# A state-space layer's skip term on TensorE, its gate from PSUM, and a softplus in three wide operations

## The diff under test

The skip weights D become KI diagonal matrices, made once by GpSimd; TensorE multiplies the activations by them into the same PSUM sums, ahead of the last-but-one accumulation of each half. The gate is then one product from PSUM per block in place of two operations. The second half's softplus keeps its four exponential steps, but its two VectorE operations in steps 10 to 13, its logarithm and its last addition are each done once over all four blocks, the two VectorE operations in step 13. Its scratch (late_e) becomes four blocks wide and takes the place of the convolution's matrices.

```diff
+        late_e = taps_flat.rearrange("p (k t) -> p k t", k=KI)
-        late_e = [take(TH), take(TH)]
+        skips = arena[:, rows_at + T:rows_at + T + KI * P].rearrange("p (k n) -> p k n", k=KI)
...
             nc.gpsimd.memset(xd_rows[BC:2 * BC, :], 1.0).then_inc(ones_row, 1)
+            pool.wait_ge(ones_row, 1)
+            nc.gpsimd.tensor_tensor(skips[:, :, :], ident[:, :].unsqueeze(1).broadcast_to([P, KI, P]),
+                                    cols[:, COLS["skip"][0]:COLS["skip"][1]].unsqueeze(2).broadcast_to([P, KI, P]),
+                                    ALU.mult).then_inc(skips_ready, 1)
...
                 if h and n == 0:
-                    pe.wait_ge(y_part, h * KI)
+                    pe.wait_ge(ym_ready, h * KI)
...
+            def skip_term(h):
+
+                pe.wait_ge(skips_ready, 1)
+                for k in range(KI):
+                    nc.tensor.matmul(ps[:, 4 + k, :], skips[:, k, :], xa[:, k, h * TH:(h + 1) * TH], start=False, stop=False)
...
                 if i:
                     accumulate(i - 1)
+                if i % NS == NS - 1:
+                    skip_term(i // NS)
...
             def late_exp(k):
-                e = late_e[k % 2]
+                e = late_e[:, k, :]
                 act.wait_ge(dtp_ready, KI + k + 1)
-                if k >= 2:
-                    act.wait_ge(sp_d_used, k - 1)
...
+            def late_ln():
+                act.wait_ge(sp_d_used, 1)
+                nc.scalar.activation(late_w, late_w, ACT.Ln).then_inc(sp_ln, 1)
...
                 if i == 13:
-                    softplus_ln(1, late_w, late_w)
+                    late_ln()
...
-            def late_softplus(k):
-
-                t = slice(TH, T)
-                dve.wait_ge(sp_w_ready, KI + k + 1)
-                link(nc.vector.scalar_tensor_tensor(out=late_e[k % 2], in0=late_w[:, k, :], scalar=-1.0, in1=late_e[k % 2],
-                                                    op0=ALU.add, op1=ALU.subtract))
-                nc.vector.tensor_tensor(dt_[:, k, t], dt_[:, k, t], late_e[k % 2], ALU.subtract).then_inc(sp_d_used, 1)
+            def late_softplus():
+
+                dve.wait_ge(sp_w_ready, NH * KI)
+                link(nc.vector.scalar_tensor_tensor(out=late_e, in0=late_w, scalar=-1.0, in1=late_e, op0=ALU.add, op1=ALU.subtract))
+                nc.vector.tensor_tensor(dt_[:, :, TH:T], dt_[:, :, TH:T], late_e, ALU.subtract).then_inc(sp_d_used, 1)
 
             def late_dt():
-                dve.wait_ge(sp_d_used, KI)
-                for k in range(KI):
-                    dve.wait_ge(sp_ln, KI + k + 1)
-                    nc.vector.tensor_tensor(dt_[:, k, TH:T], dt_[:, k, TH:T], late_w[:, k, :], ALU.add).then_inc(dt_done, 1)
+                dve.wait_ge(sp_d_used, 1)
+                dve.wait_ge(sp_ln, KI + 1)
+                nc.vector.tensor_tensor(dt_[:, :, TH:T], dt_[:, :, TH:T], late_w, ALU.add).then_inc(dt_done, KI)
...
-                        nc.vector.scalar_tensor_tensor(out=dtx[:, k, t], in0=xa[:, k, t], scalar=cc("skip", k),
-                                                       in1=ps[:, 4 + k, :], op0=ALU.mult, op1=ALU.add).then_inc(y_part, 1)
...
-                        nc.vector.tensor_tensor(dtx[:, k - 1, t], dtx[:, k - 1, t], sz[:, k - 1, t], ALU.mult).then_inc(ym_ready, 1)
+                    nc.vector.tensor_tensor(dtx[:, k, t], ps[:, 4 + k, :], sz[:, k, t], ALU.mult).then_inc(ym_ready, 1)
...
-                    if k == 1 and 0 <= i - 10 < KI:
-                        late_softplus(i - 10)
+                    if k == 1 and i == 13:
+                        late_softplus()
```

More of the change, by code:

```diff
@@ L251, in build @@
         w_dt = take(DI)
-        taps = take(KI * TAPS * P).rearrange("p (k j n) -> p k j n", k=KI, j=TAPS)
+        taps_flat = take(KI * TAPS * P)
+        taps = taps_flat.rearrange("p (k j n) -> p k j n", k=KI, j=TAPS)
+        late_e = taps_flat.rearrange("p (k t) -> p k t", k=KI)
         at[0] = 0
         early_b = take(2 * TH).rearrange("p (b t) -> p b t", b=2)
-        late_e = [take(TH), take(TH)]
         assert at[0] <= SHARED * (KD * 2 * EI + 2 * D)
@@ L268, in build @@
         assert rows_at + T <= at[0]
-        r_p = take(NT * E).rearrange("p (t e) -> p t e", t=NT)
         chosen = take(TOP * NT * E).rearrange("p (c t e) -> p c t e", c=TOP, t=NT)
         chosen_any = take_b(NT * E)
+        skips = arena[:, rows_at + T:rows_at + T + KI * P].rearrange("p (k n) -> p k n", k=KI)
+        assert rows_at + T + KI * P <= at[0] <= 2 * KD * FF
+        r_p = take(NT * E).rearrange("p (t e) -> p t e", t=NT)
         r_q = take(TOP * NT * E).rearrange("p (c t e) -> p c t e", c=TOP, t=NT)
@@ L430, in build @@
         y_last = sem("y_last")
-        y_part = sem("y_part")
+        skips_ready = sem("skips_ready")
         ym_ready = sem("ym_ready")
@@ L994, in mamba_out @@
                     pe.wait_ge(z_ready, NH * KI)
-                if tt >= TPH:
-                    pe.wait_ge(y_part, KI + 2)
                 for k in range(KI):
@@ L1276, in late_exp, with softplus_ln @@
                 nc.scalar.activation(late_w[:, k, :], e, ACT.Copy, bias=1.0).then_inc(sp_w_ready, 1)
-            def softplus_ln(h, l, w):
+            def softplus_ln():
                 for k in range(KI):
[L1280 to L1283, removed]
+                    act.wait_ge(sp_w_ready, k + 1)
+                    nc.scalar.activation(sp_l[:, k, :], sp_w[:, k, :], ACT.Ln).then_inc(sp_ln, 1)
+            def late_ln():
+                act.wait_ge(sp_d_used, 1)
+                nc.scalar.activation(late_w, late_w, ACT.Ln).then_inc(sp_ln, 1)
             def spread_c(i):
@@ L1306, in _ @@
                     softplus_exp(k - 1)
-            softplus_ln(0, sp_l, sp_w)
+            softplus_ln()
             def store_rows(h):
@@ L1671, in gate_y @@
                 dve.wait_ge(dBx_ready, 2 * (h + 1) * NS)
[L1672 to L1678, removed]
-                        nc.vector.scalar_tensor_tensor(out=dtx[:, k, t], in0=xa[:, k, t], scalar=cc("skip", k),
-                                                       in1=ps[:, 4 + k, :], op0=ALU.mult, op1=ALU.add).then_inc(y_part, 1)
[L1681 to L1684, removed]
-                        nc.vector.tensor_tensor(dtx[:, k - 1, t], dtx[:, k - 1, t], sz[:, k - 1, t], ALU.mult).then_inc(ym_ready, 1)
+                for k in range(KI):
+                    if h:
+                        dve.wait_ge(y_last, k + 1)
+                        if k == 0:
+                            dve.wait_ge(gates_ready, 1)
+                    elif k == 0:
+                        dve.wait_ge(y_acc, NS)
+                        dve.wait_ge(y_acc_pool, NS)
+                    nc.vector.tensor_tensor(dtx[:, k, t], ps[:, 4 + k, :], sz[:, k, t], ALU.mult).then_inc(ym_ready, 1)
             wide = lambda x: x.broadcast_to([P, NT, E])
```

## What the kernel has to compute

```python
dt = softplus(einsum("blr,dr->bld", dt, dt_proj_w) + dt_proj_b)
def step(h, inp):
    x_t, dt_t, B_t, C_t = inp
    h = h * exp(dt_t[:, :, None] * A[None]) + dt_t[:, :, None] * B_t[:, None, :] * x_t[:, :, None]
    return h, einsum("bdn,bn->bd", h, C_t)
y = ys + x_act * D            # the skip term
y = y * silu(z)               # the gate
out = einsum("bld,md->blm", y, out_proj_w)
```

## Where the time went without the edit

| What | Value |
|---|---|
| profiled execution, its own time | 723.47 us |
| its span | 721.7 us |
| mean granted TensorE clock | 0.925 |
| PE busy | 592.9 us, 82% of the span |
| DVE (VectorE) busy | 521.3 us, 72% |
| ACT (ScalarE) busy | 325.7 us, 45% |
| POOL (GpSimd) busy | 292.8 us, 41% |
| chain of waits that ended last, by engine | PE 45%, DVE 34%, issue 10%, ACT 5%, POOL 3% |
| matmuls against the identity, 380 to 620 us | 695 ns each, idle ahead of them 51.8 us |
| VectorE product of 128x1536 with one source in PSUM | 1754 ns |
| ScalarE operation on 128x2048 (the late gates' silu) | 1910 ns |
| ScalarE table load | 1283 ns each |
| ScalarE copy from PSUM and exponential to PSUM, 128x512 | about 580 ns and 690 ns |
| shared projection's first matmuls, PE, at the end of the scan stage | 564.66 us to 566.3 us |
| VectorE's gate for the second half | begins at 563.43 us |

### Its profile

The page is one execution under the profiler, slowest core; times in us unless marked ns, Lnnn a source line. Parts: engine busy times, 40 slices in busy tenths (PEclk is TensorE's granted clock), DMA queues, the critical chain, the costliest instruction groups (busy, mean ns, idle before and its releaser), DMA issues.

```text
span 721.7 us, 8140 instructions
## 1 busy us (share of the span) xinstructions
PE 592.9 (82%) x2534; PEld 313.7 (43%) x2534; DVE 521.3 (72%) x834; ACT 325.7 (45%) x612; POOL 292.8 (41%) x204
## 2 busy tenths in 40 slices
PE   5789999989998989929997776677577999899950
PEld 2455444435543743614432222342133677577740
DVE  1778978844446679788889999999999858233226
ACT  2315576657323134516576565244454442333313
POOL 1000000020200000396887668688886001677634
PEclk9979999999999999868999789798989999999985
DMA  4869200000200000121212113121321493333323
GB/s 157 213 174 268 100 2 3 2 2 1 95 1 0 1 0 5 45 67 59 84 63 91 59 45 109 53 85 60 97 86 36 134 269 115 95 103 100 99 92 135
DMA packets 25824, 57.80 MB, mean 80 GB/s; under 512 B 4179, under 2 KB 10067, under 8 KB 24276
## 3 DMA queue, kind: packets, MB, share of 16 engines
q1 hardware_dynamic: 20919, 46.95, 21.4%
q0 software_dynamic: 3232, 8.23, 3.7%
q10 hardware_dynamic: 1632, 2.10, 1.0%
HBM read 47.73 MB, written 9.44 MB: 79 GB/s over the span
## 4 chain that ended last, share of the span: by engine, by line
PE 45%; DVE 34%; issue 10%; ACT 5%; POOL 3%; DMA 2%; DVEq 0%; POOLq 0%; SPq 0%; ACTq 0%
DVE arena L1707 15%; PE ps L870 6%; PE ps L1126 5%; PE ps L786 5%; DVE arena L1479 4%; PE ps L771 4%; PE ps L1144 4%; PE ps L753 3%; PE ps L880 3%; PE ps L985 2%; PE ps L704 2%; PE ps L1046 1%; DVE x_tok L1518 1%; PE ps L888 1%; POOL arena L643 1%
## 5 line engine op out<-in xcount | busy, mean ns | idle before, releaser
L985 PE MATMUL ps<-arena,ident 128*128 128x512 f32 x256 | 135.5, 671 | 51.8 <-DVE arena L1720 39.0
L643 POOL TENSOR_TENSOR arena<-arena 128x1024 f32<-128x1024 f32 x64 | 151.6, 2388 | 14.9 <-DVE arena L1707 11.5
L1707 DVE TENSOR_TENSOR_SCAN arena<-ps,arena 128x512 f32<-128x512 f32 x128 | 150.2, 1232 | 2.9 <-ACT ps L1330 2.9
L1330 ACT ACTIVATE ps<-arena,cols 128x512 f32<-128x512 f32 x128 | 87.7, 688 | 111.2 <-DVE arena L1707 111.2
L1188 ACT ACTIVATE arena<-ps 128x512 f32<-128x512 f32 (+1 forms) x152 | 81.5, 577 | 65.8 <-PE ps L774 50.3
L985 PEld LDWEIGHTS ps<-arena,ident 128*128 128x128 f32 x256 | 51.8, 212 | 129.5 <-issue 56.7
L1479 DVE TENSOR_REDUCE arena<-ps 128x1 f32<-128x512 f32 (+3 forms) x152 | 91.1, 655 | 15.9 <-PE ps L756 8.6
L599 POOL DMA_DIRECT2D arena<-arena x8 | 4.7, 582 | 147.3 <-DVE arena L1474 147.3
L753 PE MATMUL ps<-arena 96*128 96x512 bf16 (+3 forms) x192 | 59.4, 346 | 4.6 <-DVE arena L1479 4.3
L870 PE MATMUL ps<-x_feat,arena 128*128 128x512 f32 x128 | 56.6, 594 | 3.2 <-DVE arena L1579 1.9
L1720 DVE TENSOR_TENSOR arena<-arena,ps 128x1536 f32<-128x1536 f32 x31 | 54.4, 1754 | 4.9 <-PE ps L985 4.0
(11 more groups left out here) (201 smaller groups left out, 956.7 us busy)
## 6 DMA issues: line engine op xcount, KB each, us to landing
arena<-bc_rows SPq DMA_DIRECT2D x64, 256.0 KB, 3.3
arena<-in_w_gu SPq DMA_DIRECT2D x4, 1408.0 KB
scratch<-arena SPq DMA_DIRECT2D x8, 384.0 KB, 3.4
arena<-scratch SPq DMA_DIRECT2D x16, 192.0 KB, 4.2
arena<-in_w_dn SPq DMA_DIRECT2D x4, 704.0 KB
arena<-scratch SPq DMA_DIRECT2D x16, 128.0 KB, 4.1
arena<-results SPq DMA_DIRECT2D x4, 512.0 KB, 5.1
x_feat<-in_x_feat ACTq DMA_DIRECT2D x4, 256.0 KB, 5.8
```

The lines of the kernel that those rows point to most:

```text
L643: nc.gpsimd.tensor_tensor(dBx[:, i % 2, k:k + 2, :], dtx[:, k:k + 2, h * TH:(h + 1) * TH], b_of(i).unsqueeze(1).broadcast_to([P, 2, TH]), ...
L985: mm = nc.tensor.matmul(ps[:, 4 + k, :], ident[:, :], hc[:, i % 2, k, :], start=(n == 0), stop=(n == NS - 1))
L1330: nc.scalar.activation(ps[:, 2 + k % 2, :], dt_[:, k, h * TH:(h + 1) * TH], ACT.Exp, scale=a_neg[:, k, n:n + 1]).then_inc(dA_ready, 1)
L1707: nc.vector.tensor_tensor_scan(hs[:, i % 2, k, :], ps[:, 2 + k % 2, :], dBx[:, i % 2, k, :], h_last[:, k, n:n + 1] if h else 0.0, ALU.mult ...
```

## Expected

The prediction took VectorE to set the pace in the scan stage. Its terms, 8.2 - 1.6 + 5.2 + 1.7 = 13.5 us saved, gave 709.4 us, range 705.0 to 714.5.

## On the chip

The edit saved 1.5% of the run time.

The changed kernel takes 711.67 us (median of 4 runs, 711.48 to 712.86), the kernel before 722.64 us beside it (722.25 to 723.7). The ratio is 0.9849, 95% interval 0.9832 to 0.9866: 11.0 us faster. The profiled execution took 712.86 us and spans 711.0 us, 10.7 us less than the 721.7 us of before.

What follows compares the result with a forecast made beforehand.

Steps and rivals of the forecast that it cites:

- VectorE bounds the scan stage, so its savings come off the span: Scan stage: VectorE never sat idle ahead of a scan over 240 us, so VectorE time removed there shortens the span.
- The second half's softplus, 8.2 us saved less 1.6 us of stall: Late softplus in the scan stage: VectorE falls from 19.1 to 10.9 us, but waiting for ScalarE gives back 1.6 us.
- The first half's gate, 5.2 us: First gate, on VectorE: 7.9 us become four operations with one source in PSUM, 2.7 us, saving 5.2 us.
- The second half's gate, 1.7 us: End of scan stage: VectorE's chain falls from 5.6 to 2.7 us, but TensorE is busy until about 566.3 us; 1.7 us counted.
- the four skip matmuls were held to fit into TensorE's idle time: Scan stage: eight more matmuls in all, 0.7 us each, fit into TensorE's 51.8 us of idle time ahead of accumulating matmuls.
- The matrices are made while GpSimd has room: Making the skip matrices on GpSimd: done while it has room, with no term in the forecast sum.
- The forecast's path to "slower": Wide softplus operations lose 2.0 us per 512 columns and skip matmuls stand on the path: 728.2 us; chance of slower 0.03.

## Review

### Why the prediction was right in its direction and range, and its gain 2.5 us too large

The forecast was 709.4 us, 13.5 us faster; measured were 711.67 us, 11.0 us faster. It lay in the range of 705.0 to 714.5 us. That the time came so close is in part luck: of the terms below, the softplus gave 2.55 us more than forecast, the gate of the second half 2.73 us less, and these two errors nearly cancel.

**The main cause.** In the scan stage, where each of the 32 steps is one state of one half of the tokens, VectorE is almost never idle: from step 8 to step 31 it was busy for 179.0 of 180.5 us before and for 164.4 of 166.6 us after. The kernel is faster because VectorE has less to do there and waits less often for GpSimd. A VectorE operation that reads two tiles from the arena, the large SBUF tile, does not run beside a GpSimd operation that reads there: whichever began first is finished, and the other is held. The subtraction of the second half's softplus paid such a wait, about 2.0 us (2.73 us in place of 0.68), in each of four steps, and its four additions, one behind the other in a later step, paid one more. Doing the first two operations of all four blocks together in one step pays the wait once, and GpSimd, told of the addition only when all of it is done, no longer meets it. That brings the eight steps in question from 69.29 to 60.14 us. Cut into narrow operations at the same places they still took 60.86 us: of the 9.15 us the grouping carries 6.9, the addition without GpSimd beside it 1.5 (less than its own 2.1, because VectorE waited 0.5 us for ScalarE there), and the width 0.7. That it is the late signal to GpSimd that frees the addition is read from the traces; no run changed the signal alone.

The page "SBUF — State Buffer" of the Trainium skill, section "SBUF: two separate sides", states this as an exclusive lock on ports that VectorE and GpSimd share: held for a whole instruction, and taken by VectorE when both inputs come from SBUF. The traces agree: one GpSimd operation of 2.36 us became 4.39 us behind a 2.56 us VectorE operation, and VectorE's subtraction then ended 2.14 us after it.

Point by point:

- **VectorE bounds the scan stage, so its savings come off the span.** Right. It saved 17.7 us of busy time, and the scan-stage segments from step 8 to step 31 shrank by 13.9 us.
- **The second half's softplus, 8.2 us saved less 1.6 us of stall.** Right mechanism, both sizes too pessimistic: 9.15 us net, not 6.6. The forecast charged the wide addition with a wait for GpSimd (4.3 us). It took 2.38 us, because GpSimd was idle just then: its next operation needs that addition's result. The stall was 0.53 us and not 1.6, since one of the two table loads counted there (1.28 us) was done while ScalarE waited 4.8 us for the subtraction. The subtraction was 4.31 us, as said, and the operation ahead of it 2.56 us in place of 2.3.
- **The first half's gate, 5.2 us.** Right: 5.05 us. Part of this is not the removed operation but the immunity of the new one: with the softplus changed alone (715.65 us), the old gate met GpSimd at a worse moment, and that step took 15.67 us in place of 13.95; the new form takes 8.90 us. So in that step the new gate is worth 6.8 us beside the new softplus and 4.5 us beside the old one (9.49 us). The whole times point the same way, 11.0 us together against 7.8 and 1.4 us alone, but that difference is within their intervals, and TensorE's clock has a part in it.
- **The second half's gate, 1.7 us.** This step failed. It cost 1.03 us. First, the gain was over-read: the end of the shared projection, behind which the output matmuls stand, was put at 566.3 us from a stretch of the timeline that was cut there, with five of eight passes shown. The whole of it ends at about 567.2 us, so the output matmuls could start little earlier than they did. With the skip matmuls out of the way the new gate gains 8.11 - 7.72 = 0.39 us. Second, the four skip matmuls were held to fit into TensorE's idle time. A float32 matmul of 512 columns is two passes, 0.86 us and not 0.7, so four take 3.43 us. They stand between the last two accumulations, where the profile of before shows 1.7 us of idle time; the longer idle time, 2.8 us, is one accumulation earlier, and they don't use it. With them moved seven steps earlier the outputs came 1.42 us sooner, and the kernel took 708.82 us; the rest of that gain stands where only TensorE's clock differed.
- **The matrices are made while GpSimd has room.** GpSimd had room and VectorE had not: the 1.37 us operation collided with the convolution, 9.69 us in place of 9.04 for its twelve operations. With it moved, 9.03 us.
- **The rest.** Not forecast, three losses. Ahead of step 8 it was 0.99 us, 0.65 of it the collision just told; but a second profile of the same kernel reached step 8 2.7 us earlier, so this can't be put down to the change. Between steps 17 and 31 it was 0.32 us: VectorE waited 0.71 us in place of 0.39 for the first output matmuls, behind a slow accumulation. Behind the first output of the second half it was 1.16 us, where the instructions are the same and TensorE's granted clock differed.

The sum in the two traces: 9.15 + 5.05 - 1.03 - 0.99 - 0.32 - 1.16 = 10.7 us, the difference of the spans. The forecast's path to "slower", a loss of 2.0 us for every 512 columns, did not come about: the wait is paid per meeting with GpSimd.

**The clock in the last segment.** The stretch of 14 us around the start of the expert tiles, before, then changed (start and end us, length, PE busy, granted clock, DMA share, GB/s):

```profile
611.00:625.00 14.00, 11.05 (x45) 0.88 0.33 94
```

```profile
599.00:613.00 14.00, 10.92 (x39) 0.76 0.33 94
```

In the eight profiles the time behind that output goes by the granted clock of this stretch: 150.86 us at 1.00 (softplus changed alone), 152.02 and 152.35 us at 0.88 (skip matmuls moved, and the kernel before), and 153.08 to 153.52 us at 0.76 (the other five). So most of the 1.16 us goes with the clock.

What stays open: why TensorE's clock is granted lower in one stretch for some of these kernels and not for others. The accumulation in step 31 took 4.54 us with the gate changed alone and with the matrices moved, at a granted clock of 0.72 in both, and 2.84 us in the changed kernel; the accumulation behind the first gate took 5.40 us in the changed kernel, at 0.62, and 3.70 us with the matrices moved, at 1.00. In the profile of the kernel with the matrices moved, this took back what the move had gained (712.28 us, against 711.18 us for the changed kernel beside it). No run controlled the clock, and executions of one kernel differ in it.

### What to carry to other kernels

Where VectorE and GpSimd work side by side, count the meetings of two-tile reads, not their columns: group such VectorE operations into one step, put them where GpSimd waits for their result, tell GpSimd only when the last of them is done, or let one source be PSUM. Work handed to an engine with idle time should go where that idle time is as long as the work: the same four matmuls were free in step 24 and cost 1.4 us in step 31. Read the end of a group from a window that holds all of it.

### What the runs showed of the hardware

- The exclusion holds both ways and for whole operations: a GpSimd product of 1,024 columns went from 2.36 us to 4.39 us behind VectorE, and two VectorE products of 0.68 us took 5.41 us behind GpSimd. VectorE's reads with one source in PSUM were untouched (four in 2.48 us beside 4.66 us of GpSimd).
- Two profiled runs of one kernel agreed within 0.02 us in every segment from step 8 on but differed by 2.7 us in the first 380 us. Ten runs of the kernel with the gate changed alone lay in two groups about 3 us apart, with a mean granted clock of 0.929 to 0.932 and of 0.923 to 0.927.
- The clock granted to TensorE in step 31 differed between kernels with the same instructions there (1.00 or 0.72 over 6 us), which was worth 1.7 us where the skip matmuls stood behind it, more than the 0.65 us that the matrices' place was worth, and nothing where they did not (softplus changed alone).
- The clock granted in one stretch of 14 us (1.00, 0.88 or 0.76) put the last segment, 150.86 to 153.52 us, in order over eight profiles with the same instructions there.
